# Second attention: where the scale and shift of queries and keys are applied, and in which order VectorE works

**Trace summary.** The page is one execution under the profiler, slowest core; times in us unless marked ns, Lnnn a source line. Parts: engine busy times, 40 slices in busy tenths (PEclk is TensorE's granted clock), DMA queues, the critical chain, the costliest instruction groups (busy, mean ns, idle before and its releaser), DMA issues. The chain is left out here.

```text
span 2154.3 us, 49068 instructions
## 1 busy us (share of the span) xinstructions
PE 1845.0 (86%) x14492; PEld 1563.9 (73%) x14493; DVE 1125.3 (52%) x2561; ACT 823.2 (38%) x1725; POOL 837.8 (39%) x1379
## 2 busy tenths in 40 slices
PE   6999994019999999999994899999739988999997
PEld 4788883008888888888883677777628766888886
DVE  4787875543333333333333666666466664444443
ACT  3666665012222222222221666666532242222222
POOL 4777772761111111111112555555333322333333
PEclk9999997559999999999996999999969998999999
DMA  6621220231111111111113811111012213333332
GB/s 215 218 73 62 73 67 30 86 81 26 28 27 27 29 26 28 27 27 27 27 20 87 290 53 61 49 61 49 31 52 76 73 64 46 52 54 54 52 51 41
DMA packets 138899, 135.63 MB, mean 63 GB/s; under 512 B 30672, under 2 KB 128080, under 8 KB 138832
## 3 DMA queue, kind: packets, MB, share of 16 engines
q1 hardware_dynamic: 112816, 99.75, 15.3%
q0 software_dynamic: 26016, 35.01, 9.6%
HBM read 64.71 MB, written 61.61 MB: 59 GB/s over the span
## 5 line engine op out<-in xcount | busy, mean ns | idle before, releaser
L57 DVE TENSOR_TENSOR f0r_hT_low<-bank,f0r_hT_high 128x512 fp32r<-128x512 f32 x134 | 92.7, 692 | 343.6 <-ACT f0r_hT_high L1447 343.6
L1437 ACT ACTIVATE f0r_sg<-bank 128x512 f32<-128x512 f32 x134 | 80.2, 598 | 482.1 <-PE bank L1364 482.1
L1570 POOL TENSOR_TENSOR f0r_turn_taken<-eps 128x1 f32<-128x1 f32 x67 | 12.3, 184 | 511.7 <-DVE f0r_index L1520 511.7
L1364 PE MATMUL bank<-high,f0r_xT_high 128*128 x536 | 181.8, 421 | 7.1 <-issue 6.4
L727 ACT COPY a_weightsT<-bank 128x512 f32<-128x512 f32 x256 | 147.6, 590 | 73.4 <-PE bank L894 70.4
L1364 PE MATMUL bank<-low,f0r_xT_high 128*128 x536 | 167.9, 394 | 0.0
L1364 PE MATMUL bank<-high,f0r_xT_low 128*128 x536 | 167.2, 393 | 0.0
L722 ACT ACTIVATE a_scores<-a_scores 128x512 f32<-128x512 f32 x256 | 161.4, 642 | 10.5 <-POOL a_scores L388 9.6
L894 PE MATMUL bank<-ident,a_scores 128*128 128x128 f32 x1024 | 155.6, 280 | 2.9 <-issue 2.6
L388 POOL TENSOR_TENSOR a_scores<-a_scores,a_mx 128x512 f32<-128x512 f32 x128 | 131.8, 1040 | 46.0 <-DVE a_mx L523 46.0
L1437 ACT ACTIVATE f1r_sg<-bank 128x512 f32<-128x512 f32 x71 | 42.6, 599 | 256.3 <-PE bank L1364 256.3
(11 more groups left out here) (262 smaller groups left out, 4793.6 us busy)
## 6 DMA issues: line engine op xcount, KB each, us to landing
slots_in<-a_zeros SPq DMA_DIRECT2D x64, 258.0 KB, 2.9
f1r_xin<-slots_in SPq DMA_DIRECT2D x71, 128.0 KB, 2.1
f0r_xin<-slots_in SPq DMA_DIRECT2D x67, 128.0 KB, 2.1
a_ctxT<-ctx SPq DMA_DIRECT2D x64, 128.0 KB, 2.1
raw<-L_ffn_w SPq DMA_DIRECT2D x2, 4096.0 KB, 18.7
X<-a_xw SPq DMA_DIRECT2D x64, 128.0 KB, 2.0
sums<-a_xw SPq DMA_DIRECT2D x32, 128.0 KB, 1.8
raw_down<-L_ffn_w SPq DMA_DIRECT2D x1, 4096.0 KB, 23.2
```

Of the source, the lines that this page charges most:

```text
L57: return dve.tensor_tensor(out, whole, high.bitcast(F32), ALU.subtract)
L1364: last = pe.matmul(out, lhs(a, c), w(b, c), start=start and number == 0 and c == 0, stop=stop and number == 2 and c == chunks - 1)
L1437: act.activation(sg[:, r, :], Gb[r][:], ACT.Silu).then_inc(silu_done, 1)
L1570: pool.tensor_tensor(turn_taken[:, p:p + 1], core.eps[:], core.eps[:], ALU.add).then_inc(turns, 1)
```

**Old kernel.**

| | before |
|---|---|
| median of the timed runs | 2158.16 us |
| the profiled execution's own time | 2156.06 us |
| its span | 2154.3 us |
| mean granted clock of TensorE | 0.941 |
| second attention, steady stretch 1380 to 1430 us: PE busy | 45.94 of 50 us, clock 1.00 |
| DVE, ACT, POOL busy there | 33.16, 32.52, 26.19 us |
| start of the scores of two tiles in a row | 1381.69 and 1393.60 us: 11.91 us per tile |

**Task.**

```python
def _layernorm(x, gamma, beta):
    mu = jnp.mean(x, axis=-1, keepdims=True)
    var = jnp.mean(jnp.square(x - mu), axis=-1, keepdims=True)
    return (x - mu) * jax.lax.rsqrt(var + EPS) * gamma + beta
qp = _layernorm(q @ Wq, q_gamma, q_beta)      # q = _layernorm(x)
kp = _layernorm(k @ Wk, k_gamma, k_beta)      # k = v = ctx_1024
vp = v @ Wv
...
attn = jnp.einsum('bqhd,bkhd->bhqk', qh, kh) * scale
attn = jax.nn.softmax(attn, axis=-1)
x = jnp.einsum('bhqk,bkhd->bqhd', attn, vh).reshape(B, S, D)
return x @ Wo + bo                            # added to x
```

**Change tried.** Gamma and beta of queries and keys are loaded as columns (two values per partition, one for each half of the 256) instead of rows spread over all partitions. GpSimd's passes are gone. Normalised queries and keys are transposed as they are, queries in two transposes instead of four, which TensorE now does right after those of the keys. After a transpose a column of the projection is a partition, so gamma and beta are applied while PSUM is evacuated: keys by ScalarE in two passes, queries by VectorE in four, with gamma and beta multiplied beforehand by a column of ones and zeros that picks even or odd heads. On VectorE the statistics of queries and keys move behind the reciprocal, the statistics of x and the division; the statistics of x get a buffer for each parity.

```diff
-            vec = {r: sb(r, [P, D]) for r in ("q_gamma", "q_beta", "k_gamma", "k_beta")}
-            qpad, qkn = sb("qpad", [P, PAR * QROW]), sb("qkn", [P, 2, D])
+            qkn = sb("qkn", [P, 2, D])
...
-            def qk_affine(t):
-                pool.wait_ge(qk_norm, 2 * (t + 1))
-                pool.tensor_tensor(qkn[:, 0, :], qkn[:, 0, :], vec["q_gamma"][:], ALU.mult).then_inc(qk_scaled, 1)
-                pool.tensor_tensor(qkn[:, 1, :], qkn[:, 1, :], vec["k_gamma"][:], ALU.mult).then_inc(qk_scaled, 1)
-                wait(pool, qt_done, t)
-                pool.wait_ge(qk_scaled, 2 * t + 1)
-                for r in range(PAR):
-                    pool.tensor_tensor(q_odd_even[:, r], as_parity(qkn[:, 0, :])[:, r],
-                                       as_parity(vec["q_beta"][:])[:, r], ALU.add).then_inc(qk_ready, 1)
-                pool.wait_ge(qk_scaled, 2 * t + 2)
-                pool.tensor_tensor(qkn[:, 1, :], qkn[:, 1, :], vec["k_beta"][:], ALU.add).then_inc(qk_ready, 1)
...
             def body_second(i, p):
                 if on(i + 1):
                     qk_std(i + 1, 1 - p)
-                if on(i + 1):
-                    qk_affine(i + 1)
                 if on(i + 3):
                     x_floor(i + 3, 1 - p)
                     x_bias(i + 3, 1 - p)
...
+            def q_affine(t):
+
+                dve.wait_ge(qt_done, t + 1)
+                wait(dve, s_done, t)
+                for r in range(PAR):
+                    for c in range(KC):
+                        last = dve.tensor_scalar(qT[:, r * KC + c, :], PT[1][:, c * P:(c + 1) * P],
+                                                 q_cols[:, 0, r, c:c + 1], q_cols[:, 1, r, c:c + 1], ALU.mult, ALU.add)
+                last.then_inc(qt_ready, 1)
...
+                for a, name in enumerate(("q_gamma", "q_beta")):
+                    for r in range(PAR):
+                        dve.tensor_scalar(q_cols[:, a, r, :], cols[name][:], half[:, r:r + 1], None, ALU.mult)
...
                     maximum(i, p, 3)
                     subtract(i, p, 2)
                     subtract(i, p, 3)
+                if on(i + 1):
+                    q_affine(i + 1)
                 if on(i - 2):
                     new_stats(i - 2, p)
                     dve.drain()
                     new_aggregate(i - 2, p)
-                if on(i + 2):
-                    qk_stats(i + 2)
                 if on(i - 1):
                     sums(i - 1)
-                if on(i + 2):
-                    dve.drain()
-                    qk_aggregate(i + 2)
                 if on(i + 4):
                     x_stats(i + 4, p)
                 if on(i - 1):
@@ -669,6 +657,10 @@
                 if on(i + 4):
                     dve.drain()
                     x_aggregate(i + 4, p)
+                if on(i + 2):
+                    qk_stats(i + 2)
+                    dve.drain()
+                    qk_aggregate(i + 2)
...
-                wait(act, qk_ready, 3 * t)
+                wait(act, qt_done, t)
                 for a in range(2):
                     act.activation(qkn[:, a, :], G[:, a * D:(a + 1) * D], ACT.Copy,
                                    scale=qkrs[:, 1, a:a + 1]).then_inc(qk_norm, 1)
...
-                act.copy(flat(kT), PT[0][:, D:2 * D]).then_inc(kt_ready, 1)
-
-            def qt(t):
-                act.wait_ge(qt_done, t + 1)
-                wait(act, s_done, t)
-                act.copy(flat(qT), PT[1][:]).then_inc(qt_ready, 1)
+                for c in range(KC):
+                    last = act.activation(kT[:, c, :], PT[0][:, D + c * P:D + (c + 1) * P], ACT.Identity,
+                                          bias=cols["k_beta"][:, c:c + 1], scale=cols["k_gamma"][:, c:c + 1])
+                last.then_inc(kt_ready, 1)
...
                     kt(i + 1)
-                    qt(i + 1)
...
             def k_transpose(t):
-                pe.wait_ge(qk_ready, 3 * (t + 1))
+                pe.wait_ge(qk_norm, 2 * (t + 1))
                 wait(pe, pt_copied, 4 * t - 5)
                 for c in range(KC):
                     last = pe.transpose(PT[0][:, D + c * P:D + (c + 1) * P], qkn[:, 1, c * P:(c + 1) * P], ident[:])
@@ -863,8 +852,8 @@
 
             def q_transpose(t):
                 wait(pe, pt_copied, 4 * t - 4)
-                for x in range(PAR * KC):
-                    last = pe.transpose(PT[1][:, x * P:(x + 1) * P], qpad[:, x * P:(x + 1) * P], ident[:])
+                for c in range(KC):
+                    last = pe.transpose(PT[1][:, c * P:(c + 1) * P], qkn[:, 0, c * P:(c + 1) * P], ident[:])
                 last.then_inc(qt_done, 1)
...
                     k_transpose(i + 1)
+                    q_transpose(i + 1)
                 if on(i + 3):
                     xn_transpose(i + 3, q)
                 if on(i - 1):
@@ -1031,8 +1021,6 @@
                 if on(i + 2):
                     q_product(i + 2, p)
                     k_product(i + 2, p, 8 * (i + 2) - 8 * p + 16)
-                if on(i + 1):
-                    q_transpose(i + 1)
                 if on(i):
                     weights_transpose(i, p, 0)
```

More of the change, by code:

```diff
@@ L22 @@
 NJ = P // GRP
-QROW = D + DH
 VROW = 2 * DH
@@ L200, in attention @@
         rsum, osb, oT = sb("rsum", [P, H]), sb("osb", [P, D]), sb("oT", [P, KC, P])
-        xst, xmv, xrs = sb("xst", [P, 6]), sb("xmv", [P, 2, 2]), sb("xrs", [P, 2, 2])
+        xst, xmv, xrs = sb("xst", [P, 2, 6]), sb("xmv", [P, 2, 2]), sb("xrs", [P, 2, 2])
         nst, nmv, nvar, nrs = sb("nst", [P, 6]), sb("nmv", [P, 2, 2]), sb("nvar", [P, 2, 2]), sb("nrs", [P, 2, 2])
@@ L211, in attention @@
         else:
-            cols = {r: sb(r, [P, KC]) for r in ("ln_scale", "ln_bias")}
+            cols = {r: sb(r, [P, KC]) for r in ("ln_scale", "ln_bias", "q_gamma", "q_beta", "k_gamma", "k_beta")}
+            half, q_cols = sb("half", [P, PAR]), sb("q_cols", [P, 2, PAR, KC])
             spread, rw_raw, w_mean = sb("spread", [P, KC, P]), sb("rw_raw", [P, KC, E]), sb("w_mean", [P, 2, KC])
-            vec = {r: sb(r, [P, D]) for r in ("q_gamma", "q_beta", "k_gamma", "k_beta")}
-            qpad, qkn = sb("qpad", [P, PAR * QROW]), sb("qkn", [P, 2, D])
+            qkn = sb("qkn", [P, 2, D])
             qkst, qkmv, qkrs = sb("qkst", [P, 2, 6]), sb("qkmv", [P, 2, 2]), sb("qkrs", [P, 2, 2])
@@ L219, in attention @@
             xz = sb("xz", [P, 2, D])
-            q_odd_even = qpad[:].rearrange("p (r w) -> p r w", r=PAR)[:, :, 0:D].rearrange(
-                "p r (m w) -> p r m w", w=PAR * DH)[:, :, :, 0:DH]
         S = [core.bank[j] for j in range(NJ)]
@@ L233, in upto @@
             return n * (min(t, nt) if isinstance(t, int) else t)
-        def as_parity(ap):
-            return ap.rearrange("p (m r w) -> p r m w", r=PAR, w=DH)
         x_loaded = core.x_loaded
@@ L257, in attention @@
             xz_loaded = [sem("xz_loaded0"), sem("xz_loaded1")]
-            qk_mv, qk_var, qk_rstd, qk_norm, qk_scaled, qk_ready, floored = (
-                sem(s) for s in ("qk_mv", "qk_var", "qk_rstd", "qk_norm", "qk_scaled", "qk_ready", "floored"))
+            qk_mv, qk_var, qk_norm, floored = (sem(s) for s in ("qk_mv", "qk_var", "qk_norm", "floored"))
             qt_done, kt_done = sem("qt_done"), sem("kt_done")
@@ L299, in weights_and_vectors @@
                 else:
[L300 to L303, removed]
+                    for r, dst in cols.items():
+                        vector(dst, io[f"L1_{'ffn' if r.startswith('ln') else 'xattn'}_{r}"])
                     vector(rw_raw, moe.router.rearrange("(c p) e -> p c e", p=P))
@@ L339, in _ @@
             if not first:
-                pool.memset(qpad[:], 0.0).then_inc(init, 1)
                 pool.memset(floor[:], EPS).then_inc(init, 1)
@@ L434, in _ @@
             if not first:
-                pool.wait_ge(init, 5)
+                pool.wait_ge(init, 4)
                 pool.wait_ge(vec_loaded, nvec)
@@ L480, in x_stats @@
                 dve.wait_ge(x_loaded[0], 16)
-                dve.bn_stats(xst[:], X[:, t, :] if first else xz[:, p, :])
+                dve.bn_stats(xst[:, p, :], X[:, t, :] if first else xz[:, p, :])
             def x_aggregate(t, p):
-                dve.bn_aggr(xmv[:, p, :], xst[:]).then_inc(x_mv, 1)
+                dve.bn_aggr(xmv[:, p, :], xst[:, p, :]).then_inc(x_mv, 1)
             def q_evacuate(t):
@@ L575, in prepare_first @@
                     dve.tensor_scalar(bq_half[:, r, :], cols["bq"][:], half[:, r:r + 1], None, ALU.mult)
+            def q_affine(t):
[6 more added lines that the diff above has]
+                last.then_inc(qt_ready, 1)
             def prepare_second():
                 dve.wait_ge(vec_loaded, nvec)
+                dve.tensor_reduce(half[:], ident[:].rearrange("p (m r w) -> p r m w", r=PAR, w=DH), AX.XY, ALU.add)
                 for c in range(KC):
@@ L1708, in laid_out @@
         a = a.reshape(H, DH)[HEADS].reshape(KC, P).T
```

(3 more changed lines are left out.)

**Forecast.** TensorE, busy about nine tenths of each 11.9 us tile, was taken as the bound of the second attention. Savings of 0.22 + 0.40 = 0.62 us times 31 tiles, 19 us, gave 2158 - 19 = 2139 us, range 2129 to 2149.

**After the run.** The edit saved 0.93% of the run time.

| | before | after |
|---|---|---|
| median of the timed runs | 2158.36 us (6 runs, 2156.8 to 2166.73) | 2140.48 us (6 runs, 2137.78 to 2142.44) |
| the profiled execution's own time | 2156.06 us | 2140.58 us |
| its span | 2154.3 us | 2138.8 us |
| mean granted clock | 0.941 | 0.940 |
| steady period of one tile in the second attention | 11.87 us | 11.25 us |

The ratio of after to before is 0.9907, with a 95% interval of 0.9888 to 0.9926: 0.7 to 1.1% faster; the two medians alone give 0.9917. The period is the time from the start of one tile's scores to the start of the next tile's, the mean of 18 tiles in one profiled execution. The two profiles differ by 15.5 us in span, and by 15.8 us between the scores of the first tile and those of the last.

A forecast was written before the change was run, and what follows sets the result against it.

The forecast's parts named there:

- TensorE's two transposes: Second attention, each tile: TensorE transposes two query blocks instead of four padded ones, 0.22 us instead of 0.44, saving 0.22 us.
- The wait ahead of the scores: Second attention, TensorE: scores begin at 1381.69 instead of 1381.29; early query transposes and VectorE's evacuation remove this 0.40 us stall.
- VectorE pays: VectorE takes four passes per tile, 1.13 us, in its 2.3 us idle time; query and key statistics begin about 0.5 us later.
- the total: Second attention, saving per tile: 0.22 us of transposes plus 0.40 us of stall, 0.62 us.
- 31 tiles times 0.62 us, 19 us: Whole kernel: the saving per tile of the second attention times its tiles, taking 2158 us to 2139 us.
- GpSimd's five passes off the path: Second attention: GpSimd loses five passes per tile, without gain, since key transposes wait for TensorE's order, not for GpSimd.
- microsecond or two for a shorter chain at the start: First tile: a shorter chain may add a microsecond or two to the saving.
- VectorE's four passes: VectorE, each tile: four passes over 128 columns at about 0.28 us each, 1.13 us, placed in its idle time.
- The rival: Later statistics delay GpSimd's power and ScalarE's normalisation; 1 us later means 0.4 us more per tile, 2170 us; slower 0.05.
- the 0.5 of the forecast: VectorE: statistics of queries and keys, now last, begin about 0.5 us later, still leaving ScalarE's normalisation on time.

**Why the forecast of 2139 us was met, and which of its steps were not.**

**The main cause.** The kernel went from 2158.4 to 2140.5 us because TensorE, which bounds the second attention, needs 11.25 us per tile instead of 11.87 (the period, from one tile's scores to the next). Of these 0.62 us, 0.44 come from two moves made together: the query transposes stand ahead of the query and key products, so that the scores no longer wait for the evacuated queries, and VectorE divides before it takes the statistics of queries and keys. With both moves alone in the kernel before, everything else kept, the period was 11.43 us. With the transposes moved alone it was 12.31, with VectorE's order changed alone 11.74. The other 0.18 come from two query transposes instead of four: with four again in the kernel after, it was 11.43 us too. Applying gamma and beta elsewhere gave nothing per tile beyond that. The runs, as a table:

| kernel | period, us | ratio of the time to before (95%) |
|---|---|---|
| before | 11.87 | 1 |
| before, transposes early | 12.31 | 1.0049 (1.0035 to 1.0062) |
| before, VectorE's new order | 11.74 | 0.9976 (0.9955 to 0.9996) |
| before, both | 11.43 | 0.9944 (0.9922 to 0.9965) |
| before, GpSimd's five passes left out | 11.89 | 0.9978 (0.9959 to 0.9997) |
| after, VectorE's old order | 12.14 | 1.001 (0.9994 to 1.0026) |
| after, four transposes | 11.43 | 0.9939 (0.9906 to 0.9972) |
| after | 11.25 | 0.9907 (0.9888 to 0.9926) |

**TensorE's two transposes, forecast 0.22 us per tile: right, 0.18 net.** In the timeline four took 0.44 us and two take 0.22. Taking them away moved the period by 0.18, as the weighted sums then waited 0.08 us longer for ScalarE's copy of the router's input in every second tile.

**The wait ahead of the scores, forecast 0.40 us: it is 0.31.** The forecast let the scores follow the first weights transposes after 0.44 us, the time that four transposes took in a row elsewhere. With nothing to wait for they follow after 0.53 us, in the kernel after and in the kernel before with early transposes alike; before it was 0.84. The size of this term was wrong by 0.09. That VectorE evacuates the queries had no part in it: with ScalarE's copy of 512 columns kept and both moves made, it was 0.53 us as well.

**"VectorE pays": wrong in kind.** The forecast took VectorE's new order for a cost, as it makes the statistics later, and took the early transposes for enough. The runs show the order as the condition of the gain. In the kernel before, TensorE and VectorE came to the output transposes together:

```profile
1380.79 0.76 DVE L501 BATCH_NORM_STATS2 a_qkst<-bank 128x6 f32<-128x256 f32 x2 [2.24 <-PE bank L820]
...
1381.69 1.17 PE L878 MATMUL bank<-a_kT,a_qT 32*128 32x128 f32 x32 [0.24 <-ACT a_qT L713]
...
1382.30 0.41 DVE L540 TENSOR_TENSOR a_osb<-bank,a_rsum 128x256 f32<-128x256 f32 x1
...
1382.79 0.44 PE L919 MATMUL bank<-ident,a_osb 128*128 128x128 f32 x2
...
1383.07 0.38 PE L941 MATMUL bank<-ident,a_xw 128*128 128x128 f32 x2
...
1383.69 0.65 PE L894 MATMUL bank<-ident,a_scores 128*128 128x128 f32 x4 [0.24 <-issue]
```

The division (L540) ends at 1382.71, 0.08 us before the output transposes (L919) start. Even where TensorE waits for the division it starts only 0.05 us after its end (1383.53 to 1383.58 with the transposes moved alone), so the slack was about 0.03 us, and none in every second tile. The division stood behind the statistics of queries and keys (L501), which wait for the key product, and TensorE computes that shortly before the scores. So when only the transposes moved up, the division came after the scores had ended: TensorE waited 0.74 us for it (0.65 in every second tile) and the kernel took 2170 us, 0.5% more than before. With the old order put back into the kernel after, it waited 0.84 us (0.64 in every second tile), and the kernel took 2160.4 us: the old order costs 0.89 us per tile (12.14 - 11.25), more than the whole gain. The Trainium skill, "Perfetto Trace Analysis", section "Optimization Strategy", tells to look at the gaps of the engine in question and at the semaphore that ends each. In this case that had to be done again for the wait that comes next, as the one of 0.31 us hid one of 0.74.

**Why the total was right all the same.** By luck. By itself the new order gives 0.13 us per tile, which the forecast did not have, and which makes up for the 0.09 of the wait and the 0.04 of the transposes. The timelines show it in two places. In every second tile the output transposes had started 0.07 us late for the division. In the other, the weights transposes had started 0.62 us after the transposes of x (above, 1383.07 to 1383.69); with the new order alone they start 0.22 after, but 0.37 us of the weighted sums' wait for the router's copy takes part of that back, and the output product starts 0.20 us earlier, counted from the scores. Half of 0.07 and 0.20 is 0.13. So 0.31 + 0.13 + 0.18 = 0.62 us. The gap of 0.62 us is put down to "issue", and its cause is open. The loop holds two tiles, so it may be the loop's turn. It is 0.66 us in the two kernels in which TensorE waited long for the division, and gone (0.22) in all that have the new order, also in the one where TensorE still waits ahead of the scores. No run changed the loop.

**31 tiles times 0.62 us, 19 us: 17.9 by the medians.** The two profiles differ by 15.8 us up to the last tile's scores and by nothing behind them. The steady part gives 0.62 us each; the ends give less. The fifth tile's scores came 2.8 us earlier (1211.68 instead of 1214.45), where four times 0.62 is 2.5. By the seventh only 1.0 of it was left (1238.29 instead of 1239.26), and the last three tiles gave 1.1 us instead of 1.9. Between the fifth tile and the seventh, TensorE waited for the context of a tile while the experts' weights were loaded and the DMA engines were busy all the time (share 1.03). It was busy 7.43 of 10 us there, and the granted clock then fell to 0.85. Waits of the kernel after, 1205 to 1230 us, and two of its stretches (busy time of PE, PEld, DVE, ACT, POOL; clock; DMA share; GB/s):

```profile
PEld bank L809 <- DMA a_ctxT<-ctx: 3.4, 2, 2.6
```

```profile
1215.00:1225.00 10.00, 7.43 (x62) 5.59 (x60) 6.25 (x17) 5.07 (x12) 1.52 (x6) 0.98 1.03 331
1225.00:1235.00 10.00, 9.25 (x99) 6.93 (x98) 6.38 (x14) 5.69 (x12) 1.91 (x5) 0.85 0.07 22
```

Before, that wait was 1.4 us and the clock 1.00 in both stretches. Without GpSimd's passes in the kernel before, the wait did not come at all; so it differs from kernel to kernel, and what moves it was not tried.

**GpSimd's five passes off the path: right.** Without them the period of the kernel before was 11.89 us, unchanged, and the time 0.2% lower. The forecast's microsecond or two for a shorter chain at the start agrees with the profiles of two kernels whose periods are equal, 11.43 us. With both moves and GpSimd's passes, the fifth tile's scores began 43.2 us after the first; with the passes gone as in the change, and four transposes, it was 41.0. Left out of the kernel before alone, the passes gave 1.8 us at the second tile and lost it again by the third.

**VectorE's four passes, forecast 1.13 us: 1.37, and it did not matter.** They start 0.32 us apart (1381.73 to 1383.02 for four), each lasts 0.40 by its record where the forecast had 0.28, and they are done 1.3 us before the scores. The Trainium skill, "VectorE: DVE Perf Modes", in its section on the TRN2 errata, gives 120 cycles plus one per column for a pass out of PSUM at 0.96 GHz; for 128 columns that makes 0.26 us, an estimate. The trace shows 0.32, so the measurement decides.

**The rival, later statistics that delay ScalarE's normalisation by 1 us and make 2170 us: did not come.** The statistics do start later, 1.67 and 1.91 us after the start of the key product instead of 1.24, near the 0.5 of the forecast. Yet the output product's wait for the normalisation fell from 6.1 to 4.2 us in 21 tiles, as ScalarE has its own copies ahead of it: it idled 0.1 us in all before 45 such passes. The price was not sound either: of 1 us more on a wait that TensorE already stands at, the forecast counted 0.4 us per tile and named no row for it. The slower kernel that was within reach was another: the same change without the new order.

**What to carry to other kernels.**

Before a wait of the bounding engine is taken away, look at how much slack its next input has: here about 0.03 us, so that closing a gap of 0.31 us alone made the kernel slower, as it brought a wait of 0.74. On an engine that works through its program in order, put what the bounding engine needs next ahead of what has to wait for that engine's latest product. A change that relieves an engine is worth only what the bounding one gets: 90 us of GpSimd's work went, and the steady period owed nothing to it.

**What the runs showed of the hardware.**

- Full-size fp32 transposes in a row start 0.11 us apart on TensorE at a granted clock of 1.00, while each record shows 273 ns. The spacing is what they cost: two more of them per tile moved what follows by 0.22 us and the period by 0.18.
- A pass of VectorE over 128 columns out of PSUM with two column operands costs 0.32 us in a row (0.40 us each by its record), where the mean records of two other shapes gave 0.28.
- Two passes of ScalarE over 128 columns with a scale and a bias column took 0.81 us together; one copy of the same 256 columns took 0.38 (records, from start to end).
